# First layer of a four-layer graph network: VectorE normalizes the features in place of GpSimd

## What was changed

`normalize_x` moves from GpSimd's program into VectorE's, with the same four operations for each group (scale and shift from one column each), the same waits and the same semaphore behind it. In VectorE's order of a turn it stands at offset 3, behind the edges' comparison and ahead of `prepare_more`, which acts in one turn only. GpSimd keeps the power and the addition.

```diff
@@ gpsimd
-            def normalize_x(g, b, _):
-
-                pool.wait_ge(ln_nmr, g + 1)
-                back(pool, a_T, g - 1)
-                for j in range(GW):
-                    last = pool.tensor_scalar(h_s[:, b, j], x_all[:, g, j], rstd[:, b, j:j + 1], nmr[:, b, j:j + 1],
-                                              ALU.mult, ALU.add)
-                last.then_inc(ln_h, 1)
-
...
-            sweep((1, [(4, ln_pow(A_PH)), (3, normalize_x), (-3, add_attended)]), (1, [(4, ln_pow(B_PH))]))
+            sweep((1, [(4, ln_pow(A_PH)), (-3, add_attended)]), (1, [(4, ln_pow(B_PH))]))
@@ vector
+            def normalize_x(g, b, _):
+
+                dve.wait_ge(ln_nmr, g + 1)
+                back(dve, a_T, g - 1)
+                for j in range(GW):
+                    last = dve.tensor_scalar(h_s[:, b, j], x_all[:, g, j], rstd[:, b, j:j + 1], nmr[:, b, j:j + 1],
+                                             ALU.mult, ALU.add)
+                last.then_inc(ln_h, 1)
+
...
             sweep((1, [(2, prepare), (4, by_pairs(ln_stats(A_PH, lambda g, b: dve.wait_ge(x_ld[b], (g - b) * 8 + 16)))),
-                            (-2, by_pairs(finish)), (3, by_pairs(ln_shift(A_PH))), (0, take_edges), (2, prepare_more)]),
+                            (-2, by_pairs(finish)), (3, by_pairs(ln_shift(A_PH))), (0, take_edges), (3, by_pairs(normalize_x)), (2, prepare_more)]),
```

## What the kernel has to compute

```python
def _layernorm(x, axis=-1, eps=1e-05):
    m = jnp.mean(x, axis=axis, keepdims=True)
    v = jnp.var(x, axis=axis, keepdims=True)
    return (x - m) / jnp.sqrt(v + eps)

def _L0_gnn_ref(hidden, mask, W_w, W_b, a_w, a_b):
    h = jnp.einsum('bnd,ed->bne', hidden, W_w) + W_b
    Dh = h.shape[-1]
    a1, a2 = (a_w[:Dh], a_w[Dh:])
    e = h @ a1
    f = h @ a2
    logits = e[:, :, None] + f[:, None, :] + a_b[0]
    u = mask * jnp.exp(logits)
    a = u / jnp.sum(u, axis=2, keepdims=True)
    return jnp.einsum('bnm,bmd->bnd', a, h)

h = jnp.maximum(_layernorm(x, axis=-1), 0.0)
x = x + _L0_gnn_ref(h, adj, L0_gnn_W_w, L0_gnn_W_b, L0_gnn_a_w, L0_gnn_a_b)
h = jnp.maximum(_layernorm(x, axis=-1), 0.0)
x = x + _L1_gnn_ref(...)      # five gated steps; then layers 2 and 3 in the same way
```

## Where the time went without the edit

| what | us |
|---|---|
| median of 3 runs | 952.92 (950.14 to 953.38) |
| the profiled execution's own time | 953.6 |
| its span in the profile | 951.8 |
| PE busy | 885.4 (93% of the span) |
| ACT busy | 771.6 (81%) |
| DVE busy | 741.0 (78%) |
| POOL busy | 681.2 (72%) |

### One profiled run, no edit

One profiled execution on the slowest core, in us unless ns is written; L12 is line 12 of the kernel. 1 busy time (PEld: TensorE's weight loads), 2 busy tenths in 40 slices (PEclk: granted clock), 3 DMA queues, 4 the chain that ended last, 5 costly groups with the idle time before them and its releaser, 6 DMA issues.

```text
span 951.8 us, 18681 instructions
## 1 busy us (share of the span) xinstructions
PE 885.4 (93%) x5465; PEld 770.3 (81%) x5465; DVE 741.0 (78%) x2642; ACT 771.6 (81%) x1581; POOL 681.2 (72%) x624
## 2 busy tenths in 40 slices
PE   4887789999999999999999976879999999999997
PEld 3877668888888888888888866758888888888886
DVE  4676766666666666666669999988999999999885
ACT  1499987777777777777776657989999999999996
POOL 3599435656777656556557756679999999899896
PEclk9799999999999999999999988999999999999999
DMA  7241000000000000000000012110100111100100
GB/s 212 67 134 35 0 2 1 1 1 1 1 1 1 1 1 1 1 1 1 1 1 1 23 39 73 48 37 19 46 27 27 27 38 37 28 27 27 34 20 23
DMA packets 48138, 25.36 MB, mean 27 GB/s; under 512 B 2851, under 2 KB 47606, under 8 KB 48038
## 3 DMA queue, kind: packets, MB, share of 16 engines
q1 hardware_dynamic: 46768, 23.44, 8.7%
q10 hardware_dynamic: 1078, 0.53, 0.2%
q0 software_dynamic: 192, 0.20, 0.1%
HBM read 18.92 MB, written 4.19 MB: 24 GB/s over the span
## 4 chain that ended last, share of the span: by engine, by line
PE 45%; POOL 30%; issue 11%; DVE 8%; ACT 4%; DMA 1%; SPq 0%; DVEq 0%; POOLq 0%; ACTq 0%
POOL edges L430 12%; PE ps L1134 11%; PE ps L1136 11%; PE ps L1135 11%; PE ps L1187 6%; POOL gT_all L423 6%; POOL edges L423 6%; PE ps L1166 4%; POOL work L373 3%; DVE bn L460 2%; POOL rstd L365 2%; ACT work L803 1%; DMA hT_all<-in_L_gnn_fc_w 1%; DVE mv L466 1%; ACT hT_all L939 1%
## 5 line engine op out<-in xcount | busy, mean ns | idle before, releaser
L398 POOL TENSOR_TENSOR work<-hT_all,work 128x512 f32<-128x512 f32 x80 | 120.6, 1507 | 158.6 <-ACT work L904 158.6
L1134 PE MATMUL ps<-split,gru_w 128*128 128x512 f32 x480 | 195.0, 406 | 1.4 <-DVE split L612 1.4
L1136 PE MATMUL ps<-split,gru_w 128*128 128x512 f32 x480 | 188.0, 392 | 0.0
L1135 PE MATMUL ps<-split,gru_w 128*128 128x512 f32 x480 | 187.2, 390 | 0.0
L430 POOL TENSOR_TENSOR edges<-edges,small 128x512 f32<-128x512 f32 x128 | 139.2, 1088 | 0.0
L1279 PE MATMUL ps<-hT_all,edges 128*128 128x128 f32 x1024 | 135.5, 275 | 0.0
L402 POOL TENSOR_TENSOR work<-work 128x512 f32<-128x512 f32 x80 | 129.5, 1619 | 6.3
L1279 PEld LDWEIGHTS ps<-hT_all,edges 128*128 128x128 f32 x1024 | 125.6, 192 | 0.8
L635 DVE SCALAR_TENSOR_TENSOR work<-ps,gate_b,work 128x512 f32<-128x512 f32 x80 | 60.1, 751 | 73.0 <-ACT work L896 72.8
L612 DVE TENSOR_TENSOR split<-hT_all,split 128x512 fp32r<-128x512 f32 x80 | 72.6, 908 | 51.1 <-ACT split L879 51.1
L1136 PEld LDWEIGHTS ps<-split,gru_w 128*128 128x128 f32 x480 | 90.1, 188 | 20.4
(11 more groups left out here) (178 smaller groups left out, 2315.1 us busy)
## 6 DMA issues: line engine op xcount, KB each, us to landing
gT_all<-in_adj SPq DMA_DIRECT2D x32, 256.0 KB, 2.9
x_all<-in_x SPq DMA_DIRECT2D x16, 256.0 KB, 3.3
work<-in_adj SPq DMA_DIRECT2D x16, 256.0 KB, 2.8
out_x<-x_all SPq DMA_DIRECT2D x16, 256.0 KB, 2.3
gru_w<-split SPq DMA_DIRECT2D x64, 4.0 KB
gru_w<-gru_w SPq DMA_DIRECT2D x64, 4.0 KB
hT_all<-in_L_gnn_fp_w ACTq DMA_DIRECT2D x1, 512.0 KB, 8.8
hT_all<-in_L_gnn_fc_w SPq DMA_DIRECT2D x1, 512.0 KB, 9.9
```

The source lines that it names most:

```text
L398: pool.tensor_tensor(flat(diff[:, b]), hT_all[:, g], flat(cand_n[:, b]), ALU.subtract).then_inc(c_d, 1)
L1134: pe.matmul(ps[:, bank], hi, split[:, b, src], start=start, stop=False)
L1135: pe.matmul(ps[:, bank], lo, split[:, b, src], start=False, stop=False)
L1136: return pe.matmul(ps[:, bank], hi, split[:, b, src + 1], start=False, stop=stop)
```

## A guess before measuring

GpSimd bounds the first layer before, ScalarE after: 3.4 us from the steady groups plus 0.8 us in the fill minus 0.3 us for the first normalizations, about 4 us off 952.92, gives 949 us, range 944.5 to 956.

## Timing with the edit

The kernel now needs 0.58% more time.

| | before | after |
|---|---|---|
| median of 7 runs, us | 952.98 (950.14 to 955.21) | 957.79 (957.10 to 959.94) |
| ratio, after to before | | 1.0058, 95% interval 1.0042 to 1.0074 |
| the profiled execution's own time | 953.6 | 957.79 |
| its span in the profile | 951.8 | 956.0 |
| DVE busy | 741.0 | 759.3 |

The account below looks back on a forecast made before the run.

Parts of the forecast that it names:

- GpSimd sets the pace before, 3.96 us a group, and is relieved of 1.75 us: First layer, steady groups: GpSimd runs without a gap at 3.96 us; losing the normalizations' 1.75 us leaves about 2.3 us.
- Four normalizations on VectorE cost about 0.8 us: First layer, each group: the four 128x128 operations with column pointers add about 0.8 us to VectorE.
- VectorE's small 128x4 product, stalled behind the addition before, loses most of its stall: First layer, each group: of the product's 1.02 us, 0.8 us is stall behind GpSimd's addition, and most of it should go.
- VectorE, without that stall, needs 3.4 us a group: First layer, steady groups: 2.4 us plus 0.8 us of normalizations is 3.2 us, about 3.4 with small gaps.
- ScalarE sets the period at 3.6: First layer, steady groups: ScalarE becomes the limit at about 3.6 us, saving 0.36 us in each of nine or ten groups.
- The fill gains about 0.8 us: First layer, pipeline fill before the steady groups: some 0.8 us saved.
- the first normalizations ahead of the weights' preparation cost 0.3: Early first layer, VectorE: these normalizations lose 0.3 us, where VectorE mostly waits for others anyway.
- The second layer behind only starts earlier: Second layer: VectorE and ScalarE set its pace in both kernels, so it only starts earlier.
- The strongest way to end slower: First layer: normalizations stall up to 1.25 us behind GpSimd's addition, 4.45 us a group, about 960 us; slower by over 0.5%: 0.20.

## Looking back

### Why the prediction was wrong

The main cause of the outcome: on VectorE the normalizations run into GpSimd's residual addition. In each steady group of four graphs one of the four 128x128 operations waits until the 1.27 us addition has ended, so the four take 2.12 us in place of 1.11. The first layer's period, the time from one group to the next, goes from 3.96 us, where GpSimd set it, to 4.47 us, where VectorE sets it. The changed kernel took 957.79 us and the one before 952.98. With the same work and only VectorE's order of stages changed, so that the addition fell beside the next statistics, the kernel took 948.28 us.

Point by point:

- *GpSimd sets the pace before, 3.96 us a group, and is relieved of 1.75 us.* Right: its idle time ahead of the power is 2.21 us a group after.
- *Four normalizations on VectorE cost about 0.8 us, judged by an operation with one column pointer (0.29 us) and by four overlapped bn_stats (0.86 us).* Too small: with two column pointers one takes 0.34 us. Without an addition the four take 1.11 us from first start to last end, and the next statistics start 1.03 us after the first of them (38.63 to 39.66 us). This was 0.2 us of a group and did not decide: with it VectorE's period is 3.45 us without the wait, where 3.4 was forecast.
- *VectorE's small 128x4 product, stalled behind the addition before, loses most of its stall, as the addition starts about 1.0 us behind the statistics and the product 0.6 us behind.* Right: it takes 0.16 us after, where it took 1.02, and starts 0.49 us behind the epsilon step (62.92 against 62.43 us). The addition starts 1.24 us behind that step (63.67).
- *So VectorE, without that stall, needs 3.4 us a group, and ScalarE sets the period at 3.6.* This is the step that failed. The sum took the stall off VectorE without asking what VectorE runs when the addition starts, and 0.98 us behind the epsilon step it starts the normalizations (63.41 us). The wait was passed from the old product to the new operations: 1.0 us in each of nine groups from 45.54 to 81.65 us, once more in the last of them. Only with the collision taken away did ScalarE fill up (19.76 of 20 us in 60 to 80 us, with the addition held back by a wait). Its period was then about 3.49 us. The kernel took 948.56 us with the addition cut to one column, 948.80 with the added wait and 948.28 with the new order, and the forecast was 949. So the total of the forecast fits the kernel in which the normalizations meet no addition. Its terms fit less well: it had 3.6 us for that period, and 0.8 us for the fill.
- *The fill gains about 0.8 us, and the first normalizations ahead of the weights' preparation cost 0.3.* The gain was too small: from the end of the preparation to the first addition it was 2.0 us. The cost was not seen: VectorE still has 0.93 us of idle time behind these normalizations before TensorE's last products of the preparation arrive.
- *The second layer behind only starts earlier.* Not so: from the ninth addition to the first of the gated steps the changed kernel took 2.0 us more. Two more waits of about 1.0 us behind an addition lie in that stretch. That they make up the 2.0 us is not shown: with VectorE's order changed an operation there also waited (1.52 us for the comparison of the edges), and the stretch was only 1.3 us longer than before.
- *The strongest way to end slower: the normalizations stall behind the addition, 4.45 us a group, about 960 us.* The mechanism is what happened, with 4.47 us a group. That the time of 957.79 us lies so near is in part luck: the sum took 14 groups at the longer period, where nine had it. The eight periods between their additions lost 4.4 us, the fill gained 2.0 and the rest of the layers up to the gated steps lost 2.0. The case had a chance of 0.20 and deserved more. A VectorE operation of only 128x4 was seen to last 1.02 us and end with an addition. The trace of before also had a `tensor_scalar` of VectorE's, the kind of operation that the change adds, doing the same near the end of the layer. This one, of 128x4 with a constant, took 0.77 us in place of 0.17 and ended 0.03 us behind the addition. The rows ahead of the forecast did not show it:

```profile
88.08 1.26 POOL L380 TENSOR_TENSOR x_all<-x_all,work 128x512 f32<-128x512 f32 x1
...
88.60 0.77 DVE L470 TENSOR_SCALAR ve<-mv 128x4 f32<-128x4 f32 x1
```

The Trainium skill's page "SBUF — State Buffer", section "SBUF: two separate sides", says that VectorE and GpSimd share a pair of ports as an exclusive lock, held for a whole instruction, which VectorE needs in a two-port mode or with two inputs from SBUF. For the addition the traces agree: the normalization that meets it takes up to 1350 ns in place of 340, the small product with two inputs from SBUF took 1.02 us in place of 0.16, and bn_stats beside an addition stays at 0.86 us for four. For the power they do not. In the kernel after it runs from 62.68 us for 1.11 us, and the small product that starts inside it at 62.92 us takes 0.16 us. So the power, though it started first, did not keep VectorE out for its whole length, and here the measurement decides. By the Trainium skill's page "VectorE: DVE Perf Modes", section "Mode 2×_2P — use both read ports for one tensor", a float32 `tensor_scalar` from SBUF to SBUF can run in a two-port mode. That the stalled operation did is a reading that fits, not a thing shown: no run here changed its mode. What is shown is which operations wait for the addition, and not the port or lock behind it.

### What to carry to other kernels

When work moves to an engine that was seen waiting behind another engine's operation, lay the new operations on the timeline against that operation: a stall that leaves the old victim falls on whatever runs there next. Add the wait to the period before calling the engine free, 2.12 us against 1.11 here. If two operations collide, change the order so that each runs beside one that does not mind; here GpSimd's addition beside bn_stats, and the normalizations beside the power, turned 5 us of loss into 5 us of gain.

### What the runs showed of the hardware

- A VectorE normalization held up by GpSimd's addition loses most of the addition's time: 1.01 us of 1.27, for an operation of 0.34 us. The other three of the four keep their length, so the loss is one wait and not a slower rate.
- Column pointers are not needed for the wait. VectorE's comparison of 128x512 with a constant took 1.50 us beside an addition, and 0.42 without one.
- Two GpSimd additions back to back (2.50 us) cost two waits (3.10 us for four normalizations). No single normalization took more than 1.35 us, so none waited through both additions: the waiting one finished and the next one took up the second wait.
- GpSimd's power on 128x4 takes 1.01 to 1.12 us in the steady groups and does not hold up VectorE's normalizations (1.12 us for four beside it, 1.11 without), nor the small product that starts 0.24 us into it. How long GpSimd works does not tell how long it keeps VectorE out.
- The same changed kernel with GpSimd made to wait 0.87 us ahead of an addition was 9 us faster (948.80 against 957.79).
